# Six tiles of images are embedded ahead of the attention, the other sixteen inside its first eight steps

## What was changed

Six tiles are embedded ahead of the attention, into four PSUM banks. Each of the steps 0 to 7 embeds two more, into the bank that the projections of k and of the values share, behind the scores of the step and the value product of the step before; the next projection into that bank waits for VectorE's adds. Images are loaded per tile (333 KB) into four buffers. The weights of the two attentions are loaded apart, the sum of the small tables is laid out by the host in one array, and the split of the experts' weights begins at step 11 instead of step 2. The loops over tiles are unrolled; GpSimd's deviations are placed between its other work.

```diff
-EVERY, FIRST = 4, 2
+EVERY, FIRST = 4, 11
+AHEAD_X, XBUF = 6, 4
+LAST_X = (NT - AHEAD_X) // 2
...
@@ sync
+            def load_x(t):
+                if t >= XBUF:
+                    sp.wait_ge(em_done, t - XBUF + 1)
+                sp.dma_start(patches[:, t % XBUF].rearrange("p c t -> p (c t)"), x[t]).then_inc(x_in[t % XBUF], 16)
...
-            load_group(0, 0)
+            load_x(0)
+            sp.dma_start(posbuf[:, :], posb_in).then_inc(consts, 16)
+            load_x(1)
             sp.dma_start(ident[:, :], ident_in).then_inc(consts, 16)
...
-            sp.dma_start(bias_cls, tok_b).then_inc(posb_a, 16)
-            sp.wait_ge(posb_a, 16)
...
+            load_x(2)
+            load_x(3)
...
+            load_qkv(0)
+            load_x(4)
+            load_x(5)
...
+            load_x(6)
+            load_x(7)
+            load_qkv(1)
...
             for g in range(STEPS):
                 if g >= 1:
                     sp.wait_ge(exp_in, g)
+                for t in range(8 + 2 * g, min(10 + 2 * g, NT)):
+                    load_x(t)
+                if g == FIRST - 2:
+                    sp.wait_ge(em_done, NT)
+                    sp.wait_ge(ea_done, NT)
+                    load_ab(0)
+                    load_w2(0)
+                    load_lb(0)
...
@@ tensor
+            def embed_first(t):
+                if t >= SH:
+                    pe.wait_ge(ea_done, t - SH + 1)
+                embed(t, allbanks[SH + t % SH][0:TT, 0:DIM])
+
+            def embed_two(g):
+                pe.wait_ge(v_in, g // 2 + 1)
+                pe.wait_ge(k01_in, g // 2 + 1 + g % 2)
+                for j in range(2):
+                    embed(AHEAD_X + 2 * g + j, pj1[0:TT, j * DIM:(j + 1) * DIM])
...
+            pe.wait_ge(wemb_in, 16)
+            for t in range(AHEAD_X - 1):
+                embed_first(t)
+            pe.wait_ge(consts, CONSTS)
             tr(0)
+            embed_first(AHEAD_X - 1)
+            pe.wait_ge(wqkv_in[0], 64)
+            pe.wait_ge(marks_in, 16 * 4)
             q01(0)
...
+                if g < LAST_X:
+                    embed_two(g)
+                if u + 1 == NP:
+                    pe.wait_ge(wqkv_in[1], 64)
...
+                        if g < LAST_X:
+                            pe.wait_ge(ea_done, AHEAD_X + 2 * g + 2)
                         (k01, values)[g % 2](u + 1)
...
@@ vector
                 if g < STEPS:
                     maxes(g)
+                if g < LAST_X:
+                    dve.wait_ge(em_done, AHEAD_X + 2 * g + 2)
+                    for j in range(2):
+                        emb_add(AHEAD_X + 2 * g + j, pj1[0:TT, j * DIM:(j + 1) * DIM])
...
@@ gpsimd
+                if g < LAST_X:
+                    for j in range(2):
+                        deviation(AHEAD_X + 2 * g + j)
```

More of the change, by code:

```diff
@@ L90, with build @@
 STORES = ((0, 10, NT + 14), (10, 16, NT + 20), (16, NT, STEPS))
-def build(nc, x, pos, tok_b, cls, w_emb, wqk_a, wqk_b, wv_a, wv_b, ln1, ln2_g, ln2_b, proj, gate, w1, b1, w2, b2,
+def build(nc, x, posb_in, w_emb, wqk_a, wqk_b, wv_a, wv_b, ln1, ln2_g, ln2_b, proj, gate, w1, b1, w2, b2,
           ident_in, aug_in, sel_in, route_in, row_in, tri_in, keep_in, slots, out):
@@ L115, in build @@
         keep_low = sb("keep_low", [P, 2])
-        embbuf = sb("embbuf", [P, 2 * GT * KC * TT + KC * DIM])
-        patches = embbuf[:, 0:2 * GT * KC * TT].rearrange("p (b g c t) -> p b g c t", b=2, g=GT, c=KC)
-        wemb = embbuf[:, 2 * GT * KC * TT:].rearrange("p (c d) -> p c d", d=DIM)
+        embbuf = sb("embbuf", [P, XBUF * KC * TT + KC * DIM])
+        patches = embbuf[:, 0:XBUF * KC * TT].rearrange("p (b c t) -> p b c t", b=XBUF, c=KC)
+        wemb = embbuf[:, XBUF * KC * TT:].rearrange("p (c d) -> p c d", d=DIM)
         st_a, st_b, st_l = (embbuf[:, i * HID:(i + 1) * HID] for i in range(3))
@@ L230, in build @@
         consts = sem("consts")
-        wemb_in, wqkv_in, late_in, end_in = sem("wemb_in"), sem("wqkv_in"), sem("late_in"), sem("end_in")
-        x_in = [sem("x_in0"), sem("x_in1")]
-        zeroed, posb_a, posb_ready = sem("zeroed"), sem("posb_a"), sem("posb_ready")
+        wemb_in, marks_in, late_in, end_in = sem("wemb_in"), sem("marks_in"), sem("late_in"), sem("end_in")
+        wqkv_in = [sem("wqkv_in0"), sem("wqkv_in1")]
+        x_in = [sem(f"x_in{i}") for i in range(XBUF)]
+        zeroed, posb_ready = sem("zeroed"), sem("posb_ready")
         half_set = sem("half_set")
@@ L263, in build, with load_qkv @@
         stored = sem("stored")
-        CONSTS = 16 * (1 + 2 * TI + 2 + 1 + 1)
+        CONSTS = 16 * 2
         @block.sync
         def _(sp):
-            def load_group(g, p):
-                sp.dma_start(patches[:, p].rearrange("p g c t -> p (g c t)"),
-                             x[bass.ds(g, 1), :, :].rearrange("a p n -> (a p) n")).then_inc(x_in[p], 16)
+            def load_x(t):
+                if t >= XBUF:
+                    sp.wait_ge(em_done, t - XBUF + 1)
+                sp.dma_start(patches[:, t % XBUF].rearrange("p c t -> p (c t)"), x[t]).then_inc(x_in[t % XBUF], 16)
+            def load_qkv(l):
+                sp.dma_start(wqka[:, l, :], wqk_a[l]).then_inc(wqkv_in[l], 16)
+                sp.dma_start(wqkb[0:AUG, l, :], wqk_b[l]).then_inc(wqkv_in[l], 16)
+                sp.dma_start(wva[:, l, :], wv_a[l]).then_inc(wqkv_in[l], 16)
+                sp.dma_start(wvb[:, l, :], wv_b[l]).then_inc(wqkv_in[l], 16)
@@ L274, in _ @@
             PIECES = -(-NROWS // (P * PIECE))
             sp.dma_start(wemb[:, :, :], w_emb.rearrange("(c p) d -> p c d", p=P)).then_inc(wemb_in, 16)
-            load_group(0, 0)
+            load_x(0)
+            sp.dma_start(posbuf[:, :], posb_in).then_inc(consts, 16)
+            load_x(1)
             sp.dma_start(ident[:, :], ident_in).then_inc(consts, 16)
-            for i in range(TI):
-                sp.dma_start(posb[i * TOK:(i + 1) * TOK, :], pos).then_inc(consts, 16)
-            sp.dma_start(bias_cls, tok_b).then_inc(posb_a, 16)
@@ L281, in _ @@
-            sp.wait_ge(posb_a, 16)
-            for i in range(TI):
-                sp.dma_start(bias_cls[i * TOK:i * TOK + 1, :], cls).then_inc(consts, 16)
-            load_group(1, 1)
-            for i in range(2):
[L286 to L289, removed]
@@ L290, in _ @@
-            sp.dma_start(wqkb[0:AUG, :, :], wqk_b.rearrange("l p n -> p l n")).then_inc(wqkv_in, 16)
-            sp.dma_start(wva[:, :, :], wv_a.rearrange("l p n -> p l n")).then_inc(wqkv_in, 16)
-            sp.dma_start(wvb[:, :, :], wv_b.rearrange("l p n -> p l n")).then_inc(wqkv_in, 16)
+            load_x(2)
+            load_x(3)
+            for i in range(2):
+                sp.dma_start(xt_b[D1:AUG, i, :], aug_in[:, 0:TT]).then_inc(marks_in, 16)
+            sp.dma_start(sel[:, :, :], sel_in).then_inc(marks_in, 16)
@@ L293, in _ @@
+            load_qkv(0)
+            load_x(4)
+            load_x(5)
+            sp.dma_start(keep_low[:, :], keep_in).then_inc(marks_in, 16)
             sp.dma_start(lnw[:, :], ln1).then_inc(late_in, 16)
@@ L328, in load_lb @@
                     sp.dma_start(st_b2[i:i + 1], b2[bass.ds(e, 1), :]).then_inc(lb_in, 16)
[L330 to L337, removed]
             for g in range(STEPS):
@@ L340, in _ @@
                     sp.wait_ge(exp_in, g)
+                for t in range(8 + 2 * g, min(10 + 2 * g, NT)):
[6 more added lines that the diff above has]
+                    load_lb(0)
+                    sp.dma_start(tri, tri_in).then_inc(tri_loaded, 16)
+                    sp.dma_start(route, route_in).then_inc(tri_loaded, 16)
+                    sp.dma_start(rows_c[:, :], row_in).then_inc(tri_loaded, 16)
                 if g == NT:
@@ L390, in _, with embed @@
         def _(pe):
[L391 to L410, removed]
+            def embed(t, o):
+                pe.wait_ge(x_in[t % XBUF], 16 * (t // XBUF + 1))
+                for c in range(KC):
+                    last = nc.tensor.matmul(o, patches[:, t % XBUF, c, :], wemb[:, c, :],
+                                            start=(c == 0), stop=(c == KC - 1))
+                last.then_inc(em_done, 1)
+            def embed_first(t):
[7 more added lines that the diff above has]
+                    embed(AHEAD_X + 2 * g + j, pj1[0:TT, j * DIM:(j + 1) * DIM])
             def spot(g):
@@ L574, in _ @@
             tr(1)
+            pe.wait_ge(ea_done, AHEAD_X)
             for g in range(END):
@@ L695, in alone, with emb_add @@
                 dve.wait_ge(s_, value)
-            def emb_add(t, j):
+            def emb_add(t, o):
                 dve.wait_ge(em_done, t + 1)
[L699 to L706, removed]
+                V.tensor_tensor(h[:, t, :], o, posb, ALU.add).then_inc(ea_done, 1)
+                dve.wait_ge(ea_done, t + 1)
+                V.bn_stats(stats[:, t % 2, :], h[:, t, :]).then_inc(stat, 1)
+                if t >= 2:
+                    dve.wait_ge(rstd_in, t - 1)
+                dve.wait_ge(stat, t + 1)
```

(42 more changed lines are left out.)

## The program it belongs to

```python
patches = _make_patches(image)                     # 64 x 36 x 768
tokens = jnp.einsum('bnd,td->bnt', patches, W) + b
tokens = jnp.concatenate([cls, tokens], axis=1)
h = tokens + pos_embedding[None, :, :]             # 64 x 37 x 192
h = h + attention1(layernorm(h), Wq, bq, Wk, bk, Wv, bv)
y = layernorm(h)
y = y + attention2(layernorm(y) * ln1_g + ln1_b, qkv_w, qkv_b) @ proj_w + proj_b
n = layernorm(y) * ln2_g + ln2_b
logits = n @ gate_w                                # top 2 of 8 experts, softmax
moe = sum over the two of gate * (gelu(n @ w1[e] + b1[e]) @ w2[e] + b2[e])
return h + y + moe
```

## Where the time went without the edit

| | |
|---|---|
| measured time, median of 3 | 668.1 us |
| the profiled execution's own time, its span | 669.54 us, 667.7 us |
| TensorE busy, matmul | 582.2 us (87%) |
| VectorE, ScalarE, GpSimd busy | 327.3, 263.8, 338.6 us |
| embedding matmuls (264 records) | 48.5 us busy, 17.1 us idle ahead of them |
| mean TensorE clock granted | 0.919 of full speed |
| transfers | 54.5 MB, 82 GB/s over the span |

### One profiled run, no edit

How to read it: one execution, slowest core, us unless ns; L and a number is a source line. 1 busy time by engine, 2 the same in 40 slices (tenths; PEclk the granted TensorE clock), 3 DMA queues, 4 the chain that set the end, 5 groups by cost and what they waited for, 6 DMA issues and landing times.

```text
span 667.7 us, 19154 instructions
## 1 busy us (share of the span) xinstructions
PE 582.2 (87%) x7146; PEld 504.2 (76%) x7147; DVE 327.3 (49%) x778; ACT 263.8 (40%) x471; POOL 338.6 (51%) x460
## 2 busy tenths in 40 slices
PE   3699699999999989999999997510899999999992
PEld 3698688888888868888888886400788988888882
DVE  1344035555565545467665656550245455455450
ACT  0000146565656554666655544100433333333320
POOL 0244324566655662142667665784045666645444
PEclk9799599999999998999999995555899999999997
DMA  4543615554664531110021121132223322334310
GB/s 146 163 163 123 164 61 169 168 146 126 173 195 143 167 119 50 49 50 2 13 74 25 23 54 23 29 78 46 62 44 53 53 43 50 51 49 62 41 13 2
DMA packets 56021, 54.50 MB, mean 82 GB/s; under 512 B 9897, under 2 KB 50481, under 8 KB 55958
## 3 DMA queue, kind: packets, MB, share of 16 engines
q1 hardware_dynamic: 42838, 46.18, 23.6%
q0 software_dynamic: 13120, 7.42, 8.1%
HBM read 28.21 MB, written 26.75 MB: 82 GB/s over the span
## 4 chain that ended last, share of the span: by engine, by line
PE 79%; DMA 6%; POOL 5%; issue 4%; DVE 2%; SPq 2%; ACT 1%; POOLq 0%; DVEq 0%; ACTq 0%
PE psum L630 12%; PE psum L643 11%; PE psum L429 9%; PE psum L431 8%; PE psum L478 5%; PE psum L468 5%; PE psum L504 5%; PE psum L397 4%; DMA embbuf<-in_x 3%; PE psum L453 3%; PE psum L514 3%; POOL slots L1196 3%; PE psum L492 2%; PE psum L454 2%; PE psum L552 2%
## 5 line engine op out<-in xcount | busy, mean ns | idle before, releaser
L1237 POOL DMA_INDIRECT out<-wqka,dest x52 | 93.1, 1790 | 85.5 <-DVE wqka L942 41.6
L760 DVE TENSOR_REDUCE mx<-psum 111x12 f32<-111x1332 f32 x44 | 68.0, 1546 | 56.1 <-PE psum L468 50.2
L429 PE MATMUL psum<-xt_a,wqka 128*128 128x222 f32 x264 | 79.4, 383 | 2.0 <-ACT xt_b L993 2.0
L431 PE MATMUL psum<-xt_b,wqkb 68*128 68x222 f32 x264 | 73.6, 360 | 0.0
L1196 POOL DMA_INDIRECT slots<-rows,pos_i x44 | 61.4, 1395 | 16.0 <-issue 16.0
L1023 ACT ACTIVATE ptbuf<-psum 111x1332 f32<-111x1332 f32 x44 | 56.4, 1281 | 21.7 <-PE psum L492 21.7
L397 PE MATMUL psum<-embbuf 128*111 128x192 f32 x264 | 48.5, 346 | 17.1 <-DMA embbuf<-in_x 11.0
L1098 ACT ACTIVATE qkbuf<-psum 128x1536 f32<-128x1536 f32 x26 | 37.7, 1451 | 63.3 <-DVE wqkb L932 40.2
L630 PE MATMUL psum<-wqka,w1ah 128*128 128x256 f16 x312 | 60.3, 274 | 0.3 <-issue 0.3
L397 PEld LDWEIGHTS psum<-embbuf 128*111 128x111 f32 x264 | 46.0, 188 | 19.0 <-issue 12.3
L429 PEld LDWEIGHTS psum<-xt_a,wqka 128*128 128x128 f32 x264 | 46.9, 197 | 8.2 <-issue 3.9
(11 more groups left out here) (171 smaller groups left out, 1329.8 us busy)
## 6 DMA issues: line engine op xcount, KB each, us to landing
slots<-w2l SPq DMA_DIRECT2D x16, 970.0 KB, 6.6
embbuf<-in_x SPq DMA_DIRECT2D x11, 666.0 KB, 3.9
embbuf<-in_w SPq DMA_DIRECT2D x24, 192.0 KB, 4.2
embbuf<-in_w SPq DMA_DIRECT2D x8, 576.0 KB, 4.7
embbuf<-in_w SPq DMA_DIRECT2D x8, 384.0 KB, 3.4
ptbuf<-slots SPq DMA_DIRECT2D x13, 194.0 KB, 2.5
vtbuf<-slots SPq DMA_DIRECT2D x13, 194.0 KB, 2.5
out<-h SPq DMA_DIRECT2D x2, 432.0 KB, 2.8
```

The source lines that it names most:

```text
L429: nc.tensor.matmul(o, wqka[:, l, m * P:(m + 1) * P], xt_a[:, :, :].rearrange("p b t -> p (b t)"), start=True, stop=False)
L431: last = nc.tensor.matmul(o, wqkb[0:AUG, l, m * P:(m + 1) * P], xt_b[:, :, :].rearrange("p b t -> p (b t)"), start=False, stop=True)
L760: V.tensor_reduce(slots_of_mx[:, :, 0:MT], s_ps.rearrange("p i (m t) -> p i m t", t=TT), AX, ALU.max, negate=True).then_inc(max_top, 1)
L1237: pool.indirect_dma_start(by_token, bass.IndirectOffsetOnAxis(ap=dest[:, p, j:j + 1], axis=0), yg[:, p, j, :], None, bounds_check=last_row ...
```

## Timing with the edit

Faster: a run takes 2.9% less time than it did.

The kernel after took 650.68 us (median of 4 runs, 648.18 to 652.11) against 668.59 us for the kernel before (4 runs, 667.36 to 670.92). The ratio is 0.9708, with a 95% interval of 0.9668 to 0.9748: about 18 us less. The profiled executions differ by 19.3 us (spans 667.7 and 648.4 us), at a mean TensorE clock of 0.919 and 0.93.

What follows compares the result with a forecast made beforehand. The prediction took TensorE to bound the kernel where the change acts: 668.1 us, less 83.7 - 33 for earlier first scores, plus 33.3 for embedding in the steps, gave 650.7 us; it predicted 650 us, range 642 to 659.

Steps and rivals of the forecast that it cites:

- a sum of 650.7: Whole kernel: 668.1 - (83.7 - 33) + 33.3 = 650.7 us, from the earlier first scores and the dearer steps.
- the embedding ahead of the attention waited for images after every two tiles: Before the attention: 24 matmuls (two tiles) take 4.16 us, then TensorE waits 4.04 or 3.82 us for the next images.
- the start of the first scores: Front: scores(0) move from 83.72 us to 31 us, 33 with some waiting for the layer's weights.
- the price in the steps: Eight embedding steps: sixteen moved tiles come onto TensorE, 8 x 4.16 = 33.3 us, giving steps of about 10.8 us.
- the way to 678 us: Embedding steps: late images (12 us against 10.8) and a falling clock add 3.5 us a step; slower had chance 0.04.
- VectorE had room: Embedding steps: VectorE gets two adds with statistics, about 2 us a step, and was busy only 35.70 of 66 us.
- TensorE's gap near 245 us: Later in the attention: this existing gap was to stay; no size given.
- the late cost: Steps 11 to 42: weight conversions moved beside VectorE's choice of experts may cost 1 or 2 us.
- an earlier start: Front: the start may be better than allowed by as much as the 1 or 2 us lost to weight conversions.

## Review

### Why the time came out as predicted, though one step of the prediction was wrong

The prediction was 650 us, with a sum of 650.7; the kernel took 650.68 us. The direction and the range (642 to 659) held. Point by point:

**Wrong: that the embedding ahead of the attention waited for images after every two tiles.** The prediction said that in the kernel before two tiles take 4.16 us and TensorE then waits 4.04 or 3.82 us, so that the embedding there was not bound by TensorE. It took these from the chain that ended last, where a transfer stands between two pieces of TensorE; TensorE was on other tiles meanwhile. Its own timeline has eighteen tiles in 37.2 us with idle times of 0.2 to 0.4 us. So placing sixteen tiles in the attention's steps, the change's most visible part, was worth nothing: 33.09 us ahead of the attention became 31.04 us in the steps, and with all 22 tiles put ahead again, and the rest of the change kept, the kernel took 650.58 us, against 650.68. The sum was not hurt since it used the difference of two start times and not this reading; so the number came out without the reason for it.

**The cause of the 18 us: the passage from embedding to attention and the start, about half each.** In the kernel before, the first two tiles were normalised only when all 22 were embedded; TensorE idled 7.63 us there and ran the first projections largely at half clock (10.47 us against 6.44 us). In the kernel after, the transposes of the first two tiles stand ahead of the last early tile and the gap is 0.17 us. By the traces that is 7.46 + 4.03 = 11.5 us. With all 22 tiles ahead of the attention the kernel took 650.58 us; with TensorE's first transposes and GpSimd's first normalisation besides put back behind all embedding, it took 660.54 us: the passage is worth 10 us. The start gives as much: six tiles were done at 22.5 us instead of 32.5. The kernel that has all of the change but the passage and the interleaving began its attention 11.9 us ahead of the kernel before (first maxima at 72.68 us against 84.57) and took 11 us less (660.54 against 671.66 beside it). On that chip the two parts thus make 21 us, where the two kernels of the result, run at another time, differ by 18. The late losses of some 4 us are in both of these kernels.

Of the start, one part was tried alone: with only the sum table laid out by the host, and without the waits that went with it, the attention began 3.6 us earlier (ratios 0.9922 and 0.996 in two runs, the second with an interval that holds 1). The other 8.3 us (attention at 80.94 us with the table alone, at 72.68 with all but the passage) came with loads per tile into four buffers, four PSUM banks in place of two, unrolled loops, weights loaded by layer, and small tables put behind images. Putting two more groups of images (two tiles each) ahead of all the weights, without these, only moved a wait: it was 7.28 us behind the fourth tile and became 7.85 us behind the eighth. Of those parts none was tried alone, so their shares stay open.

**Right in kind, and a little off in size: the start of the first scores.** It was put at 33 us and came at 29.08, where the kernel before has 83.72. TensorE began at 6.00 us as forecast, six tiles were done after 16.5 us (15 allowed), and the projections took 6.44 us where 8 to 10 were allowed: with no gap ahead of them they ran at clock 1.00, at 0.38 us a pair.

**Right: the price in the steps.** The eight steps that embed two tiles each were to take 33.3 us more (8 x 4.16); they took 31.04 more. Images came in time in every step, and TensorE was busy 83.06 of 83.40 us there, so the way to 678 us, late images and a falling clock, didn't open. VectorE had room, as said: it was busy 36.54 of those 83.40 us. TensorE's gap near 245 us stayed too, as said: its one wait there, 3.1 us for VectorE's maxima, stands in both traces.

**Mis-sized: the late cost.** The prediction allowed 1 or 2 us for the split of the experts' weights beside the choice of experts, and set it off against an earlier start. It measured 2.5 us in the one step from 42 to 43 (10.00 us against 7.48). With the split one step earlier the kernel took 646.28 us and that step 7.42 us, so the meeting of the last expert's biases with the choice of experts was the cause of these 2.5 us. That kernel was about 4 us faster in all. Of the rest, 2 us lie behind the start of step 43, where its clock stayed up longer (0.70 against 0.50 over ten microseconds); that the meeting lowered it is not shown, as the kernel before had 0.50 there without a meeting. The errors of the front (3.9 us too late), of the steps (2.3 us too dear) and of what lies behind them (4.3 us of the lead lost, where the sum has nothing) leave 1.9 us between the sum's 17.4 us and the 19.3 us of the profiled executions. That the medians agree with the sum to a tenth of a microsecond is luck.

The lead shrank by another 1.8 us in the experts' part (from 21.13 to 19.3 us), whose code is unchanged; in the first 20 us of it the clock was 0.79 against 0.85. 1.1 us of it are lost up to the second group of matmuls (9.26 us behind the first transposes against 8.15), as TensorE's clock came back later. Why it did is open, and no run isolated it.

The Trainium skill, "TensorE: Matmul & The Clock Gate", section "What's actually happening", says that the throttled clock is the default and that activity releases it. The traces agree: with all tiles ahead the clock is 1.00 from 20 to 53 us, through dense embedding, and behind the later gaps of 6 to 8 us it is 0.50 at first. At the very start the profile shows 1.00 behind 6.00 us without work, but the first twelve matmuls took 4.17 us and twelve later ones 2.17, so their pace was the low one there too. The Trainium skill, "DMA: Bandwidth & Descriptors", section "Two DMAs through the same engine are not ordered", says that within one queue of an engine descriptors start in order. The run with two groups of images ahead of the weights fits it: the images ahead came early, those behind them late. It can't tell the queue's order from the order in which SyncE issued them.

### What to carry to other kernels

Before work is interleaved to hide a wait, read the busy engine's own timeline for the wait: a transfer between two pieces of the chain may have run under the other buffer's work. Look first at the seams between phases, where a pipeline drains: normalising and transposing the first tiles ahead of the end of the phase before was worth 10 us here, interleaving sixteen tiles nothing. When a background task is moved in time, check each step for a meeting with a serial part on its engine: one step earlier gave 4 us here, 2.5 of them in the step of the meeting.

### What the runs showed of the hardware

- A gap costs more than its length. Behind the passage of 7.63 us the first projections took 4.03 us longer, largely at half clock; behind 6.13 us of idling two tiles took 6.52 us instead of 4.15.
- After eleven transfers of 3.5 MB together had been issued in 5 us, three of SyncE's next four issues took 2.2 to 3.2 us where issues had taken 0.35 to 0.6 us before. So tables of 2 and 4 KB took part in holding up the issue of 666 KB of images, which then took 8.35 us to land instead of 3.9.
- When TensorE's clock falls can differ between kernels that are alike in the stretch: between the start of step 43 and the experts' first transposes the kernel before with the host's table alone took 63.73 us, its clock at 0.50 from the start, and the one with two groups of images ahead of the weights as well took 60.31 us, its clock at 1.00 for the first 7.5 us.
- Moving the split of the weights by one step, which took 2.3 us of VectorE's work out of the way of a serial part, changed the whole kernel by 4 us.
